# Broadcast loads of the embedding rows in a CIN tower: two 64-partition halves of 2 KB rows, or 128 partitions of 8 KB runs

## Chip, cores and metric

The kernel runs on one core of one Trainium2 chip. The metric is the device time of one execution in microseconds (us), taken as the median of three runs. Each engine of the core has an instruction stream of its own: TensorE (PE in the profile; its weight loads are PEld), VectorE (DVE), ScalarE (ACT), GpSimd (POOL) and SyncE (SP, whose queue only issues transfers here). Transfers between device memory and the on-chip memory of 128 partitions run on 16 DMA engines.

## What is computed

A recommender tower for a batch of 512 samples. Thirty-two embedding rows of 16 numbers are gathered per sample; three layers of a compressed interaction network (CIN) follow, and a small perceptron makes one score of each sample. Cut to what matters:

```python
e = jnp.stack([tbl_f[ids[:, f]] for f in range(32)], axis=1)      # (512, 32, 16)
x0 = h = e
for i in range(3):
    z = (x0[:, :, None, :] * h[:, None, :, :]).reshape(B, 32 * G, 16)
    y = relu(einsum('oc,bce->boe', W[i], z) + b[i])               # 128 outputs
    x_keep, h = (y[:, :64], y[:, 64:]) if i != 2 else (y, y)
    xs.append(x_keep)
z = sum(concatenate(xs, axis=1), axis=2)                          # (512, 256)
h = relu(concatenate([z, dense_ctx], axis=1) @ W_top1 + b_top1)
h = relu(h @ W_top2 + b_top2)
y = h @ W_top3
```

In layers 1 and 2, G is 64, so each contracts over 32 x 64 = 2048 products, one for each pair of a field of x0 and a row of h.

## The kernel before, in words

The batch goes in 16 chunks of 32 samples; 32 samples times 16 embedding places make 512 columns, so one field of one chunk is a row of 512 floats, 2 KB. For each chunk POOL gathers the embeddings (`gather`, line 276; eight indirect transfers), SP stores them to a scratch tensor in device memory, `x0_dram` (`store_x0`, line 220; 32 fields and 16 of them repeated), and loads them back in the arrangements that the layers want.

- Layer 0 takes `rest_rot` and `rot` (`load_rot`, line 227): four transfers, whose source window begins with a dimension of 32 rows.
- Layers 1 and 2 take `xrep` (`load_xrep`, line 245): a tile of 128 partitions x 16 product tiles x 512 columns, 4 MB, for each of two buffers. Product tile j pairs h (64 rows, held twice, on both partition halves) with field 2j on partitions 0 to 63 and field 2j + 1 on partitions 64 to 127. So each field's row is repeated over 64 partitions. Four transfers fill it: for each of two parts (eight product tiles) and each half, 64 partitions by eight rows of 2 KB. In each, the outermost dimension of source and destination counts 64, and a partition's eight rows lie two rows apart in device memory.

SP's program (lines 259 to 262) is, for each chunk c: `store_x0(c)`, `load_rot(c)`, `load_xrep(c)`. The store waits for the gathers; `load_rot` waits for the store to land and for the last chunk's layer 0 to have used `rot`; `load_xrep` waits, from chunk 2 on, for layer 2 of chunk c - 2 to have used the buffer. After the last chunk SP issues the loads for the perceptron (lines 263 to 269) and the store of the scores (line 271). Ahead of the loop it issues thirteen transfers for indices and weights (lines 208 to 218).

DVE multiplies (`make_layer`, line 375): eight units of two product tiles per layer, each one instruction on 128 x 1024 floats (`multiply`, line 344). Before units 0 and 4 of layer 1 it waits for the two transfers of that part of `xrep`. Five of the units are fed to PE as they are ("P"), three are split in a high and a low part by ACT and POOL ("S"). PE accumulates 16 product tiles per layer (`cross`, line 480), in the order layer 1 of chunk c, layer 0 of chunk c + 1, layer 2 of chunk c. ACT brings the sums back with the bias and ReLU (`evacuate`, line 571). The order in every engine's stream is written out by hand.

The weights of layers 1 and 2 are laid out on the host (`_laid_out`, line 628; line 658), so that row p of product tile j belongs to the pair that partition p holds.

Of the kernel before, what the change touches and what calls it, by code (L numbers as in the profile page):

```python
# [12 lines left out]
P = 128  # L13
FIELDS = 32
EMB = 16
HALF = 64
COLS = 512
# [7 lines left out]
CROSS_TILES = FIELDS * HALF // P  # L25
UNIT = 2
UNITS = CROSS_TILES // UNIT
# [13 lines left out]
SPLIT_RING = 5  # L41
LAG = 2
LOW_LAG = 3
XREP_PARTS = 2


def kind_of(layer, c, k, chunks):

    if layer == 2 and c == chunks - 1 and KINDS[k] == "D":
        return "S"  # L50
    return KINDS[k]


def cin_tower(nc, ids, table, w0a, w0b, w0_rest, w1, w2, biases, dense,
# [10 lines left out]
    x0_dram = nc.dram_tensor("x0_rows", (chunks, ROWS, COLS), F32, kind="Internal").ap()  # L65
# [30 lines left out]
    with ExitStack() as ctx:  # L96
        def sb(name, shape, dt=F32):
            return ctx.enter_context(nc.sbuf_tensor(name, shape, dt))
# [4 lines left out]
        def sem(name):  # L103
            return ctx.enter_context(nc.semaphore(name))
# [7 lines left out]
        xrep = sb("xrep", [P, 2, CROSS_TILES, COLS])  # L112
# [63 lines left out]
        rot_loaded = [sem(f"rot_loaded{k}") for k in range(UNITS0)]  # L176
        xrep_loaded = [[sem(f"xrep_loaded_{'ab'[u]}{q}") for q in range(XREP_PARTS)] for u in range(2)]
        w0_folded = sem("w0_folded")
# [27 lines left out]
        @block.sync  # L206
        def _(sp):
            sp.dma_start(idx_local[:], ids).then_inc(ids_loaded, 16)
            sp.dma_start(w0_sb[:], w0a).then_inc(w0_loaded, 16)
            sp.dma_start(w0b_sb[:], w0b).then_inc(w0_loaded, 16)  # L210
            for part in range(3):
                sp.dma_start(w_rest[FIELDS * part:FIELDS * (part + 1), :], w0_rest).then_inc(w0_loaded, 16)
            sp.dma_start(bias_sb[:], biases).then_inc(bias_loaded, 16)
            for layer, w in ((1, w1), (2, w2)):
                sp.dma_start(w_whole[layer], w[:, PLAINS:UNITS]).then_inc(w_loaded[layer], 16)
                sp.dma_start(w_plain[layer][:], w[:, 0:PLAINS]).then_inc(w_loaded[layer], 16)
            sp.dma_start(dense_sb[:], dense).then_inc(dense_loaded, 16)
            sp.dma_start(top1d_sb[:], top1[2 * P:2 * P + EMB, :]).then_inc(dense_loaded, 16)

            def store_x0(c):  # L220
                u = c % 2
                sp.wait_ge(rows_gathered[u], 16 * LOOKUPS * (c // 2 + 1))
                rows = x0_dram[c].rearrange("f (s n) -> (f s) n", s=QUARTER)
                sp.dma_start(rows[0:P, :], gathered[:, u, :]).then_inc(x0_stored[u], 16)
                sp.dma_start(rows[P:ROWS * QUARTER, :], gathered[0:P // 2, u, :]).then_inc(x0_stored[u], 16)

            def load_rot(c):
                sp.wait_ge(x0_stored[c % 2], 32 * (c // 2 + 1))
                if c:
                    sp.wait_ge(rest_made, c)  # L230
                    sp.wait_ge(plain_made, plain_no[0, c - 1, UNITS0 - 1] + 1)
                at = x0_dram[c]

                def window(first_row, *dims):
                    return bass.AP(tensor=at.tensor, offset=at[first_row:first_row + 1, :].offset,
                                   ap=[[COLS * step, count] for step, count in dims] + [[1, COLS]])

                sp.dma_start(rest_rot[:], window(0, (1, FIELDS), (FIELDS // 2, 2))).then_inc(rest_loaded, 16)
                sp.dma_start(rot[:, 0, :], window(0, (1, FIELDS), (0, QUARTER))).then_inc(rot_loaded[0], 16)
                for k in range(UNITS0):  # L240
                    sp.dma_start(rot[:, 1 + UNIT * k:1 + UNIT * (k + 1), :],  # L241
                                 window(UNIT * k, (1, FIELDS), (PAIR_TILES, QUARTER), (1, UNIT))
                                 ).then_inc(rot_loaded[k], 16)

            def load_xrep(c):
                u = c % 2
                if c >= 2:
                    sp.wait_ge(plain_made, plains_to[2, c - 2])
                    sp.wait_ge(split_made, splits_to[2, c - 2])
                per = CROSS_TILES // XREP_PARTS  # L250
                for q in range(XREP_PARTS):
                    for half in range(2):
                        win = x0_dram[c][2 * per * q + half:2 * per * q + half + 1, :]
                        src = bass.AP(tensor=win.tensor, offset=win.offset,
                                      ap=[[0, HALF], [2 * COLS, per], [1, COLS]])
                        sp.dma_start(xrep[HALF * half:HALF * (half + 1), u, per * q:per * (q + 1), :],  # L256
                                     src).then_inc(xrep_loaded[u][q], 16)

            for c in range(chunks):
                store_x0(c)  # L260
                load_rot(c)
                load_xrep(c)
            sp.dma_start(top1_bias_sb[:], top1_bias).then_inc(top_loaded, 16)
            sp.dma_start(top2_bias_sb[:], top2_bias).then_inc(top_loaded, 16)
            sp.dma_start(top3_sb[:], top3).then_inc(top_loaded, 16)
            sp.wait_ge(plain_made, plains_to[2, chunks - 2])
            sp.wait_ge(split_made, splits_to[2, chunks - 2])
            sp.dma_start(top1_sb, top1[0:2 * P, :].rearrange("(t p) n -> p t n", t=2)).then_inc(top_loaded, 16)
            sp.dma_start(top2_sb, top2).then_inc(top_loaded, 16)
            sp.wait_ge(score_ready, 1)  # L270
            sp.dma_start(out, out_sb[:]).then_inc(out_stored, 16)
            sp.wait_ge(out_stored, 16)
# [50 lines left out]
        def _(dve):  # L323
# [51 lines left out]
            def make_layer(layer, c):  # L375
                dve.wait_ge(h_ready[layer - 1], 2 * (c + 1))
                for k in range(UNITS):
                    if layer == 1 and k % (UNITS // XREP_PARTS) == 0:
                        dve.wait_ge(xrep_loaded[c % 2][k // (UNITS // XREP_PARTS)], 32 * (c // 2 + 1))
                    make_unit(layer, c, k)  # L380
                    if k >= LAG and kind_of(layer, c, k - LAG, chunks) == "D":
                        make_low(layer, c, k - LAG)
                for k in range(UNITS - LAG, UNITS):
                    if kind_of(layer, c, k, chunks) == "D":
                        make_low(layer, c, k)
# [242 lines left out]
def _laid_out(inputs):  # L628

    import numpy as np  # L630

    f = {k: np.asarray(v) for k, v in inputs.items()}
    a = {}
    tables = [f[f"tbl_{i}"] for i in range(FIELDS)]
    starts = np.cumsum([0] + [t.shape[0] for t in tables[:-1]])
    batch = f["ids"].shape[0]
    chunks = batch // SAMPLES


    rows = f["ids"].T.reshape(FIELDS, chunks, QUARTER, LOOKUPS).transpose(0, 2, 1, 3).reshape(P, -1)  # L640
    offsets = np.repeat(starts.astype(rows.dtype), QUARTER * LOOKUPS).reshape(P, LOOKUPS)
    a["ids"] = np.concatenate([rows, offsets], axis=1)
    a["table"] = np.concatenate(tables, axis=0)


    w0 = f["L0_rec_W0"].reshape(P, FIELDS, FIELDS)
    g, k, t = np.meshgrid(np.arange(FIELDS), np.arange(QUARTER), np.arange(PAIR_TILES), indexing="ij")
    other = (g + PAIR_TILES * k + t) % FIELDS
    a["w0a"] = w0[:, g, other].reshape(P, P, PAIR_TILES).transpose(1, 2, 0)
    w0b = w0[:, other, g]  # L650
    w0b[:, :, 0, 0] = 0
    a["w0b"] = w0b.reshape(P, P, PAIR_TILES).transpose(1, 2, 0)

    g = np.arange(FIELDS)
    a["w0_rest"] = w0[:, g, (g + FIELDS // 2) % FIELDS].T
    for i in (1, 2):

        w = f[f"L0_rec_W{i}"].reshape(P, UNITS, UNIT, P).transpose(3, 1, 2, 0)
        a[f"w{i}"] = w[:, PLAIN_UNITS + SPLIT_UNITS]
    a["biases"] = np.stack([f[f"L0_rec_b{i}"] for i in range(3)], axis=1)  # L660
    a["dense"] = f["dense_ctx"].T
    a["top1"] = f["W_top1"]
    a["top1_bias"] = f["b_top1"].reshape(-1, P).T
    a["top2"] = f["W_top2"].reshape(-1, P, f["W_top2"].shape[1]).transpose(1, 0, 2)
    a["top2_bias"] = f["b_top2"].reshape(-1, P).T
    a["top3"] = f["W_top3"].reshape(-1, P).T
    return {k: np.ascontiguousarray(v) for k, v in a.items()}
# [16 lines left out]
```

## Time and profile before

| | |
|---|---|
| median of three runs | 536.05 us (535.31 to 537.02) |
| profiled execution, its own time | 537.88 us |
| DVE busy in it | 384.6 us, 72% |
| POOL busy in it | 385.3 us, 72% |
| ACT busy in it | 212.3 us, 40% |
| moved by DMA in it | 96.95 MB, 181 GB/s on average |
| mean granted TensorE clock | 0.987 of full speed |

A busy share is an average over the span. A busy PE is not PE at its peak. Transfers are listed at their issue, with the time until they have landed; their packets are counted by size. The share of the DMA engines' time is the sum of the packets' durations over 16 engines, and passes 1 slightly where packets overlap.

### The profile page before, as it was taken

The numbers are of one execution on the slowest core, as the hardware profiler recorded it, in microseconds if no ns is written. First come the engines' busy times: TensorE is split into PE (matmuls) and PEld (weight loads), VectorE is DVE, ScalarE is ACT, GpSimd is POOL, SyncE is SP. The second block draws the span as 40 slices with busy tenths as digits, with TensorE's granted clock in tenths as the row PEclk, the third lists the DMA queues.
The fourth block names the chain that finished last, engine by engine and source line by source line (L and its number), as shares of the span: only waits on it lengthen the run. The fifth ranks groups of instructions, "written<-read, shape, count | busy, mean of one in ns | idle before, by whom it ended". The sixth has DMA issues, their size and how long they took to land.

```text
span 536.1 us, 4217 instructions
## 1 busy us (share of the span) xinstructions
PE 496.0 (93%) x1412; PEld 267.2 (50%) x1412; DVE 384.6 (72%) x345; ACT 212.3 (40%) x270; POOL 385.3 (72%) x245
## 2 busy tenths in 40 slices
PE   0138999999999999999999999999999999999998
PEld 0014555555555455555555555555555555555452
DVE  1226779778797887878787978788796779795610
ACT  1212534435353534435353535453443535252303
POOL 6705887979686888879797888787897969555400
PEclk9988999999999999999999999999999999999899
DMA  6697979899796979797998979697979899794000
GB/s 214 154 206 200 200 166 232 161 226 194 195 212 183 215 186 202 184 224 144 244 185 221 201 197 225 172 210 193 208 168 209 166 237 188 183 211 115 1 0 0
DMA packets 51896, 96.95 MB, mean 181 GB/s; under 512 B 5409, under 2 KB 10753, under 8 KB 51874
## 3 DMA queue, kind: packets, MB, share of 16 engines
q1 hardware_dynamic: 47778, 95.62, 79.9%
q0 software_dynamic: 4096, 1.06, 1.7%
q8 instruction: 11, 0.18, 0.1%
q14 instruction: 11, 0.09, 0.1%
HBM read 95.09 MB, written 1.57 MB: 180 GB/s over the span
## 4 chain that ended last, share of the span: by engine, by line
DMA 52%; PE 15%; POOL 12%; DVE 8%; SPq 6%; issue 5%; ACT 1%
DMA xrep<-x_rows 40%; POOL gathered L280 10%; DMA gathered<-table,idx 8%; PE y L476 7%; DVE z_plain L345 4%; SPq L256 3%; DMA x_rows<-gathered 3%; DVE rest_whole L329 2%; POOL rest_parts L287 2%; DVE z_whole L345 1%; PE y L466 1%; SPq L241 1%; PE h L534 1%; PE y L453 1%; PE y L455 1%
## 5 line engine op out<-in xcount | busy, mean ns | idle before, releaser
L476 PE MATMUL y<-z_plain,w_plain 128*128 128x512 f32 x640 | 303.3, 596 | 9.6 <-DVE z_plain L345 9.6
L296 POOL TENSOR_TENSOR z_low<-z_whole,z_high 128x1024 fp32r<-128x1024 f32 x96 | 225.8, 2377 | 66.2 <-ACT z_high L549 66.0
L345 DVE TENSOR_TENSOR z_plain<-xrep,h 128x1024 f32<-128x1024 f32 x160 | 190.4, 1213 | 81.8 <-DMA xrep<-x_rows 47.1
L476 PEld LDWEIGHTS y<-z_plain,w_plain 128*128 128x128 f32 x640 | 121.2, 190 | 105.1 <-issue 89.8
L549 ACT ACTIVATE z_high<-z_whole 128x1024 fp32r<-128x1024 f32 x96 | 101.3, 1055 | 156.2 <-DVE z_whole L345 156.2
L280 POOL DMA_INDIRECT gathered<-table,idx x128 | 130.8, 1022 | 36.9 <-issue 36.6
L345 DVE TENSOR_TENSOR z_whole<-xrep,h 128x1024 f32<-128x1024 f32 x96 | 116.3, 1211 | 0.2 <-POOL z_low L296 0.2
L453 PE MATMUL y<-z_high,w_high 128*128 128x512 f32 x192 | 100.9, 525 | 0.0
L466 PE MATMUL y<-z_low,w_high 128*128 128x512 f32 x192 | 97.7, 590 | 2.3 <-POOL z_low L296 2.3
L439 PE MATMUL y<-z_plain,w_sb 128*128 128x512 f32 x128 | 59.6, 608 | 25.2 <-DVE z_plain L338 25.2
L455 PE MATMUL y<-z_high,w_low 128*128 128x512 f32 x192 | 75.7, 394 | 0.0
L546 ACT ACTIVATE h<-y,bias_sb 64x512 f32<-64x512 f32 x64 | 41.7, 652 | 71.9 <-PE y L466 62.2
L338 DVE TENSOR_TENSOR z_plain<-rot 128x1024 f32<-128x1024 f32 x32 | 41.4, 1302 | 28.2 <-DMA rot<-x_rows 28.2
L466 PEld LDWEIGHTS y<-z_low,w_high 128*128 128x128 f32 x192 | 36.2, 191 | 50.4 <-issue 41.7
L549 ACT ACTIVATE rest_parts<-rest_whole 32x512 fp32r<-32x512 f32 x48 | 30.2, 629 | 52.6 <-DVE rest_whole L329 51.8
L439 PEld LDWEIGHTS y<-z_plain,w_sb 128*128 128x128 f32 x128 | 24.5, 193 | 51.1 <-issue 47.9
L453 PEld LDWEIGHTS y<-z_high,w_high 128*128 128x128 f32 x192 | 36.5, 190 | 22.9 <-issue 11.1
L455 PEld LDWEIGHTS y<-z_high,w_low 128*128 128x128 f32 x192 | 36.4, 190 | 19.8 <-issue 11.8
L287 POOL TENSOR_TENSOR rest_parts<-rest_whole,rest_parts 32x512 fp32r<-32x512 f32 x16 | 28.0, 1752 | 19.3 <-ACT rest_parts L549 19.2
L546 ACT ACTIVATE kept<-y,bias_sb 64x512 f32<-64x512 f32 (+1 forms) x48 | 32.8, 683 | 20.6 <-PE y L466 19.8
L329 DVE TENSOR_TENSOR rest_whole<-rest_rot 32x512 f32<-32x512 f32 x16 | 29.2, 1827 | 5.0 <-DMA rest_rot<-x_rows 5.0
L396 DVE TENSOR_REDUCE sums<-kept 128x32 f32<-128x512 f32 x16 | 10.8, 673 | 9.9 <-ACT kept L546 9.9
(27 smaller groups left out, 70.7 us busy)
## 6 DMA issues: line engine op xcount, KB each, us to landing
xrep<-x_rows SPq DMA_DIRECT2D x64, 1024.0 KB, 17.8
rot<-x_rows SPq DMA_DIRECT2D x32, 512.0 KB, 5.6
rot<-x_rows SPq DMA_DIRECT2D x16, 256.0 KB, 3.1
gathered<-table,idx POOLq DMA_INDIRECT x128, 8.5
rest_rot<-x_rows SPq DMA_DIRECT2D x16, 128.0 KB, 2.1
w_plain<-w SPq DMA_DIRECT2D x2, 640.0 KB, 7.3
x_rows<-gathered SPq DMA_DIRECT2D x16, 64.0 KB, 2.0
xrep<-top SPq DMA_DIRECT2D x2, 512.0 KB, 8.6
```

Source lines behind the costliest of these rows:

```text
L280: nc.gpsimd.indirect_dma_start(out=gathered[:, u, q * EMB:(q + 1) * EMB], out_offset=None, in_=table, in_offset=bass.IndirectOffsetOnAxis( ...
L296: nc.gpsimd.tensor_tensor(out=z_low[:, no % SPLIT_RING, :, :], in0=z_whole[:, whole_no[layer, c, k] % WHOLE_RING, :, :], in1=z_high[:, no ...
L329: nc.vector.tensor_tensor(out=rest_whole[:], in0=rest_rot[:, 1, :], in1=rest_rot[:, 0, :], op=ALU.mult).then_inc(rest_made, 1)
L338: nc.vector.tensor_tensor(out=z_plain[:, no % PLAIN_RING, :, :], in0=rot[:, 1 + UNIT * k:1 + UNIT * (k + 1), :], in1=rot[:, 0:1, :].to_bro ...
L345: return nc.vector.tensor_tensor(out=to, in0=xrep[:, c % 2, UNIT * k:UNIT * (k + 1), :], in1=h[layer - 1][:].unsqueeze(1).to_broadcast([P, ...
L439: last = nc.tensor.matmul(acc[:], w0_sb[:, UNIT * k + t, :], z_plain[:, no % PLAIN_RING, t, :], start=k + t == 0, stop=False)
L453: nc.tensor.matmul(y_of(layer, c)[:], w_high[layer][:, j, t, :], z_high[:, no % SPLIT_RING, t, :], start=False, stop=False)
L455: nc.tensor.matmul(y_of(layer, c)[:], w_low[layer][:, j, t, :], z_high[:, no % SPLIT_RING, t, :], start=False, stop=False)
L466: last = nc.tensor.matmul(y_of(layer, c)[:], w_high[layer][:, j, t, :], z_low[:, no % SPLIT_RING, t, :], start=False, stop=end and t == UN ...
L476: last = nc.tensor.matmul(y_of(layer, c)[:], w_plain[layer][:, j, t, :], z_plain[:, no % PLAIN_RING, t, :], start=k + t == 0, stop=False)
L546: return nc.scalar.activation(dst, src, ACT.Relu, bias=bias)
L549: return nc.scalar.activation(dst, src, ACT.Copy)
```

## The change

Product tile j now pairs h with field j on partitions 0 to 63 and with field 16 + j on partitions 64 to 127. The rows that a partition wants lie side by side in device memory, four rows of 2 KB in one run of 8 KB. `xrep` comes in four parts of four product tiles, each by one transfer to all 128 partitions: the source window is 2 (halves, 16 rows apart) x 64 (the same run again) x 2048 floats, the destination 128 partitions x 2048 floats. The bytes are the same, 1 MB a transfer and 4 MB a chunk. Each part has its own semaphore, so DVE waits before units 0, 2, 4 and 6 of layer 1, for one transfer each. The weights are arranged on the host to suit.

```diff
-XREP_PARTS = 2
+XREP_PARTS = 4
...
                 per = CROSS_TILES // XREP_PARTS
                 for q in range(XREP_PARTS):
-                    for half in range(2):
-                        win = x0_dram[c][2 * per * q + half:2 * per * q + half + 1, :]
-                        src = bass.AP(tensor=win.tensor, offset=win.offset,
-                                      ap=[[0, HALF], [2 * COLS, per], [1, COLS]])
-                        sp.dma_start(xrep[HALF * half:HALF * (half + 1), u, per * q:per * (q + 1), :],
-                                     src).then_inc(xrep_loaded[u][q], 16)
+                    win = x0_dram[c][per * q:per * q + 1, :]
+                    src = bass.AP(tensor=win.tensor, offset=win.offset,
+                                  ap=[[CROSS_TILES * COLS, 2], [0, HALF], [1, per * COLS]])
+                    sp.dma_start(xrep[:, u, per * q:per * (q + 1), :].rearrange("p j n -> p (j n)"),
+                                 src).then_inc(xrep_loaded[u][q], 16)
...
                     if layer == 1 and k % (UNITS // XREP_PARTS) == 0:
-                        dve.wait_ge(xrep_loaded[c % 2][k // (UNITS // XREP_PARTS)], 32 * (c // 2 + 1))
+                        dve.wait_ge(xrep_loaded[c % 2][k // (UNITS // XREP_PARTS)], 16 * (c // 2 + 1))
...
-        w = f[f"L0_rec_W{i}"].reshape(P, UNITS, UNIT, P).transpose(3, 1, 2, 0)
+        w = f[f"L0_rec_W{i}"].reshape(P, 2, CROSS_TILES, HALF).transpose(1, 3, 2, 0).reshape(P, UNITS, UNIT, P)
```

## Rows read from the trace of the kernel before

**Rows 1.** The page: its head, and PE's busy time (us, share, instructions).

```profile
span 536.1 us, 4217 instructions
...
PE 496.0 (93%) x1412; PEld 267.2 (50%) x1412; DVE 384.6 (72%) x345; ACT 212.3 (40%) x270; POOL 385.3 (72%) x245
```

**Rows 2.** Waits of PE, whole span: us in total, times, longest.

```profile
PE y L439 <- DVE z_plain L338: 25.2, 2, 24.9
PE y L476 <- DVE z_plain L345: 9.6, 2, 7.8
```

**Rows 3.** Windows of 30 us from 50 to 498 us: sum over fifteen windows.

```profile
sum 448.00, PE 445.75 PEld 244.07 DVE 359.06 ACT 191.68 POOL 355.20; mean PE 29.72 PEld 16.27 DVE 23.94 ACT 12.78 POOL 23.68
```

**Rows 4.** The chain that ended last, by engine.

```profile
DMA 52%; PE 15%; POOL 12%; DVE 8%; SPq 6%; issue 5%; ACT 1%
```

**Rows 5.** Waits of DVE, whole span: for xrep.

```profile
DVE z_plain L345 <- DMA xrep<-x_rows: 47.1, 17, 8.7
```

**Rows 6.** DMA issues: tile, count, KB each, median us to landing.

```profile
xrep<-x_rows SPq DMA_DIRECT2D x64, 1024.0 KB, 17.8
rot<-x_rows SPq DMA_DIRECT2D x32, 512.0 KB, 5.6
rot<-x_rows SPq DMA_DIRECT2D x16, 256.0 KB, 3.1
...
rest_rot<-x_rows SPq DMA_DIRECT2D x16, 128.0 KB, 2.1
...
x_rows<-gathered SPq DMA_DIRECT2D x16, 64.0 KB, 2.0
...
x_rows<-gathered SPq DMA_DIRECT2D x16, 32.0 KB, 2.5
...
score<-out_sb SPq DMA_DIRECT2D x1, 2.0 KB
```

**Rows 7.** The page's DMA packets by size, and POOL's own queue.

```profile
DMA packets 51896, 96.95 MB, mean 181 GB/s; under 512 B 5409, under 2 KB 10753, under 8 KB 51874
...
q0 software_dynamic: 4096, 1.06, 1.7%
```

**Rows 8.** DMA packets from 533 to 537 us, where only the score store runs.

```profile
DMA packets 2, 0.00 MB, mean 1 GB/s; under 512 B 1, under 2 KB 1, under 8 KB 2
```

**Rows 9.** Windows: engines' busy time, then PE clock, DMA share, GB/s.

```profile
3.00:4.00 1.00, 0.00 (x0) 0.00 (x0) 0.00 (x0) 0.00 (x0) 0.71 (x2) 1.00 1.03 386
8.00:9.00 1.00, 0.00 (x0) 0.00 (x0) 0.00 (x0) 0.00 (x0) 0.69 (x2) 1.00 1.04 408
55.00:73.00 18.00, 17.70 (x50) 9.20 (x50) 14.88 (x13) 8.82 (x11) 15.69 (x13) 1.00 1.07 203
79.00:82.00 3.00, 3.00 (x11) 1.78 (x10) 3.00 (x3) 0.68 (x1) 2.25 (x1) 1.00 1.01 335
```

**Rows 10.** Timeline of SP from 33 to 53 us: start, us, line, transfer.

```profile
33.34 0.48 SPq L225 DMA_DIRECT2D x_rows<-gathered  x1
46.88 0.32 SPq L238 DMA_DIRECT2D rest_rot<-x_rows  x1
...
47.82 1.25 SPq L241 DMA_DIRECT2D rot<-x_rows  x2
49.12 3.34 SPq L256 DMA_DIRECT2D xrep<-x_rows  x4
```

**Rows 11.** The chain in order of time (start, us): first xrep load; tail.

```profile
22.35 24.16 DMA xrep<-x_rows
...
498.39 3.63 PE z_psum L503 x8
```

**Rows 12.** Timelines of DVE and PE from 37 us, and one window's clock.

```profile
37.49 1.22 DVE L345 TENSOR_TENSOR z_plain<-xrep,h 128x1024 f32<-128x1024 f32 x1 [8.66 <-DMA xrep<-x_rows]
...
38.85 3.52 PE L476 MATMUL y<-z_plain,w_plain 128*128 128x512 f32 x4 [7.76 <-DVE z_plain L345]
...
37.00:40.00 3.00, 1.15 (x2) 0.66 (x3) 2.51 (x3) 0.13 (x1) 0.00 (x0) 0.50 1.07 202
```

## The prediction

> **What bounds the kernel now.** I read the page's busy times first, then PE's waits, then windows, and only then the chain. PE is busy 496.0 of 536.1 us [rows 1]. It waits 25.2 us for the first product of layer 0 and 9.6 us for two products of layer 1 [rows 2]; both waits for layer 1 lie in the first 50 us, since from 50 to 498 us PE is busy 445.75 of 448.00 us [rows 3]. So PE bounds the middle, and only the start has something to give. The chain says otherwise at first sight: DMA has 52% of it [rows 4], and DVE waits 47.1 us for `xrep` in 17 waits [rows 5]. But DVE has slack: its waits do not reach PE after the start. The transfers take most of the time they have, about 24 us [rows 11] of some 30 us a chunk (448 us are about fifteen of the sixteen chunks), so they are the next bound, with little room.
>
> **On how many DMA engines a transfer runs.** This decides the case, so I work it out from packet counts. By lines 208 to 271 and the issue view, there are 179 transfers from SP: 64 of `xrep`, 48 of `rot`, 16 of `rest_rot`, 32 stores of rows [rows 6], 18 of weights, indices and biases and one of scores. Of all packets, 5409 are under 512 B [rows 7]. Four tiles (the biases and `top3`) have 128 rows of 8 to 16 B: 512. The 128 gathers left 4096 packets in POOL's queue [rows 7] for 1.05 MB, 16 data packets of 512 B and 16 small ones each: 2048 small. What is left is 5409 - 512 - 2048 = 2849 = 178 x 16 + 1. So 178 transfers close with 16 small packets, one from each engine, and one with a single one. That one is the store of the scores: alone in its window, it left two packets, one of 2 KB and one small [rows 8]. It ran on one engine.
>
> What sets the two apart in the code is the outermost dimension. Both sides of the 178 have an outermost count that 16 divides (16, 32, 64, 128; `rot` has 32 at the source and 128 at the destination); the scores have one row. The changed transfer is the first whose source begins with a dimension of 2, against 128 partitions at the destination. If the work is shared out by a factor common to the two outermost counts, two engines get it, and fourteen get none. No row shows a count between 1 and 16, and a single row of 2 KB could hardly be split, so the rows fit this reading but do not prove it.
>
> The Trainium skill (DMA: Bandwidth & Descriptors, the section on why a DMA increments its semaphore by 16 and not by 1) states that rule: the transfer is split over the largest number of engines, up to 16, that divides both sides' slowest dimension above 1. The section Rules for kernel authors of that page warns of an outermost dimension under 16. By the rule the sum is the forecast below; were all transfers split in 16, it would be the first rival.
>
> **The change part by part**, on two engines. Each engine gets, per chunk, four transfers x 64 runs x 8192 B = 2.097 MB of `xrep` in place of 0.262 MB.
>
> - Rate of an engine. The nearest rows by run length are the weight loads (up to 5 KB): 408 GB/s over 16 engines [rows 9], 25.5 GB/s each. Loads of `rot`, 4 KB runs, go at 335 GB/s [rows 9], 20.9 each. `xrep` itself, 2 KB runs repeated, goes at 203 [rows 9], 12.7 each; but 2 KB runs of the first weights go at 386 [rows 9], so the low rate is not one of short packets. It is of sixteen engines on one row, or on half of the partitions, and two engines at 51 GB/s together ask a quarter of what that row shows. I take 25.5, the row nearest by size and by lack of sharing: 2.097 MB / 25.5 GB/s = 82.2 us a chunk. As bounds I keep 20.9 (100.2 us) and, since no row has an engine alone, 28 as an estimate a tenth above the best row (74.8 us).
> - What cannot overlap. SP issues the next chunk's store early, but it lands only when `xrep` is through: the store issued at 33.34 lets `rest_rot` go at 46.88 [rows 10], right after `xrep` landed at 22.35 + 24.16 = 46.51 [rows 11]. So per chunk: 0.37 us to the issue of `rest_rot`; 1.7 us to its first data (it lands after 2.1 us [rows 6], of which 0.4 are 128 KB at 335 GB/s); then `rest_rot` and `rot`, 1.44 MB at 335 GB/s, 4.3 us on all engines. `xrep` is issued 2.2 us after `rest_rot` [rows 10], within this, and follows at once. Together 6.4 us. The store adds 0.3 us, and the gathers 16 packets per engine at 36 ns (1.7% of 16 x 536.1 us over 4096 packets [rows 7]): 0.6 us.
> - One chunk then takes 82.2 + 6.4 + 0.3 + 0.6 = 89.5 us. All its computing, some 30 us at full clock [rows 3], lies beside the next loads. Even at the half clock that PE has after idling (0.50, the 1.2 GHz level [rows 12]) it is under 60 us.
> - Waits. DVE waits four times per layer 1 instead of twice, each for one transfer. These waits now hold up everything: behind them on DVE stand the next `rest_whole`, layer 0 and layer 2, and PE, ACT and POOL wait for those. SP still issues four transfers a chunk; its cost and the host's order of the weights add nothing beside 82 us.
> - Sum. First `xrep` landed: 22.35 [rows 11] + 82.2 + 0.6 = 105.2. The last, 15 chunks on: 1447.7. Then one product (1.22) and two units of four matmuls at half clock (3.52 each [rows 12]), 8.3; then what before ran from 498.39 [rows 11] to 536.1, 37.7. The loads for the perceptron, 1 MB behind the last `xrep` on all engines, take 3 us and hide there. Span 1493.7. The profiled execution took 537.88 us, 1.8 above its span, and the median 536.05, 1.8 below that: as a median, **1494 us**.
>
> An estimate from the same page of the Trainium skill (Specifications), about 27 GiB/s per engine, would give 72.3 us a chunk and a sum of 1335 us; no row here shows such a rate.
>
> **The rivals.**
> 1. **All 16 engines share it** (the change does what its words say), by runs and not by the outermost count. For it: 128 destination partitions are enough for sixteen, and POOL's and SP's other loads all use sixteen. Against: no transfer here has its source cut inside its second dimension. At 335 GB/s four parts land 3.1 us apart from 22.35 us on: 25.5, 28.6, 31.7, 34.9. DVE could use the first at 37.49 - 8.66 = 28.8 [rows 12], so its first waits vanish, PE's 9.6 us [rows 2] with them, and the four matmuls at half clock gain 1.8. In the middle PE has 2.25 us left to give. 536.05 - 11.4 = 525 us, faster. It decides as soon as a transfer uses eight engines or more: then a chunk's loads stay under 30 us.
> 2. **Two engines, at the old rate of 12.7 GB/s each**, if the repeat of one run is what is slow for a single engine. For it: the repeated rows are the slowest loads here [rows 9]. Against: the 386 GB/s row, and the share of two engines above. 165.1 us + 7.3 = 172.4 a chunk; 22.35 + 165.7 + 15 x 172.4 + 46.0 = 2820 us.
>
> **How the numbers follow.** Two engines at 20.9 to 28 GB/s: 0.84, by the packet counts and the shape of the source. Rival 1: 0.10. Rival 2 or another rate below 20.9: 0.05. No change beyond 0.3%, which is about what a measurement of this kernel can tell: 0.01. So faster 0.10, same 0.01, slower 0.89. At 28 GB/s a chunk is 74.8 + 7.3 = 82.1 and the sum 1375; at 20.9 it is 107.5 and the sum 1782, and with 4 us more a chunk for pauses where each of four transfers closes, 1846. Range 1375 to 1850, in which I see 0.80; both rivals lie outside.
>
> **What would show it.** Right: packets under 512 B fall by 64 x 14, from 5409 to 4513; GB/s near 51 and a DMA share near 0.13 in long stretches; `xrep` parts landing about 20 us apart; PE busy under 40% of the span, DVE's wait for `xrep` the largest, a chunk every 90 us. Wrong in the step that decides: 5409 small packets, and rates over 300 GB/s. Wrong in the rate: 4513, but another spacing of the parts. Wrong in the overlap: more than 7 us between the last packet of one `xrep` and the first of the next.

## The result, and the profile after

The changed kernel takes 1454.08 us (median of four runs, 1453.55 to 1454.55) against 536.53 us for the kernel before beside it: 2.709 times as long (interval 2.699 to 2.720). The page of the profiled execution (1453.66 us):

```profile
span 1451.9 us, 4248 instructions
...
PE 645.6 (44%) x1412; PEld 319.0 (22%) x1412; DVE 369.9 (25%) x345; ACT 210.6 (15%) x270; POOL 378.1 (26%) x245
...
DMA packets 26424, 96.95 MB, mean 67 GB/s; under 512 B 4513, under 2 KB 9857, under 8 KB 18210
```

The bytes are those of before. The packets under 512 B fell from 5409 [rows 7] to 4513, by 896 = 64 x 14: each of the 64 loads of `xrep` now closes on two engines instead of sixteen. One window shows the same in a stretch where `xrep` loads with only a store of rows, some 2 GB/s on average, beside it (engines' busy time, then PE clock, DMA share, GB/s):

```profile
60.00:100.00 40.00, 10.57 (x18) 5.15 (x18) 4.71 (x4) 2.11 (x2) 4.72 (x2) 0.59 0.13 55
```

A share of 0.13 is two engines of sixteen, fully busy; before it was 1.07 at 203 GB/s [rows 9]. The waits of DVE and PE (us in total, times, longest) answer to [rows 2] and [rows 5]:

```profile
DVE z_plain L346 <- DMA xrep<-x_rows: 855.8, 49, 18.9
...
PE y L477 <- DVE z_plain L346: 778.3, 64, 16.4
```

The 49 waits are not all: fifteen more, 125.7 us, are those for the first part of a chunk, which the same view lists under "issue". So the bound has moved from PE to these loads. DVE's timeline shows their rhythm: the first product after each of the last three parts of chunk 0, then after the last part of chunk 15.

```profile
63.93 1.22 DVE L346 TENSOR_TENSOR z_plain<-xrep,h 128x1024 f32<-128x1024 f32 x1 [17.34 <-DMA xrep<-x_rows]
...
83.70 1.22 DVE L346 TENSOR_TENSOR z_plain<-xrep,h 128x1024 f32<-128x1024 f32 x1 [17.41 <-DMA xrep<-x_rows]
...
103.48 2.35 DVE L346 TENSOR_TENSOR z_plain<-xrep,h 128x1024 f32<-128x1024 f32 x2 [17.43 <-DMA xrep<-x_rows]
...
1407.22 2.35 DVE L346 TENSOR_TENSOR z_plain<-xrep,h 128x1024 f32<-128x1024 f32 x2 [18.92 <-DMA xrep<-x_rows]
```

Parts land 19.8 us apart; an engine moves 0.524 MB of each, so 26.5 GB/s. Chunks follow each other every (1407.22 - 103.48) / 15 = 86.9 us: 79.1 of loading and 7.8 in which `xrep` does not load. SP's timeline shows where that pause begins:

```profile
59.33 19.38 SPq L224 DMA_DIRECT2D x_rows<-gathered  x1
78.76 0.51 SPq L225 DMA_DIRECT2D x_rows<-gathered  x1
103.84 0.32 SPq L238 DMA_DIRECT2D rest_rot<-x_rows  x1
...
131.21 35.97 SPq L224 DMA_DIRECT2D x_rows<-gathered  x1
```

The store of chunk 1 is issued by 79.3 us, and `rest_rot`, which waits for it to land, only at 103.84, right behind `xrep`, as before at 46.88 [rows 10]. The issues themselves now take long: the store of one chunk 19.38 us, that of the next 35.97, where one took 0.48 before [rows 10]. That SP is held while the two engines are behind fits this, as one part takes 19.8 us to load; no run tests it. After 1407.22, 44.7 us of computing remain.

### The profile page after: what moved, and what is told of

The parts are those of the page before. It is cut to its first block, busy times and chain, and to the rows that moved or that the text cites. A ratio compares the mean times of both kernels' runs of the same rounds, so it can differ in the third digit from the quotient of the medians.

```text
span 1451.9 us, 4248 instructions
## 1 busy us (share of the span) xinstructions
PE 645.6 (44%) x1412; PEld 319.0 (22%) x1412; DVE 369.9 (25%) x345; ACT 210.6 (15%) x270; POOL 378.1 (26%) x245
## 2 busy tenths in 40 slices
DMA packets 26424, 96.95 MB, mean 67 GB/s; under 512 B 4513, under 2 KB 9857, under 8 KB 18210
## 4 chain that ended last, share of the span: by engine, by line
SPq 65%; DMA 28%; PE 3%; another core or an unknown queue 2%; issue 1%; POOL 0%; DVE 0%; ACT 0%
SPq L257 38%; DMA x_rows<-gathered 25%; SPq L224 25%; DMA xrep<-x_rows 3%; SPq L241 1%; PE y L477 1%; SPq L239 1%; PE h L535 0%; POOL gathered L281 0%; SPq L238 0%; PE z_psum L530 0%; PE z_psum L504 0%; PE z_psum L511 0%; PE y L467 0%
## 5 line engine op out<-in xcount | busy, mean ns | idle before, releaser
L477 PE MATMUL y<-z_plain,w_plain 128*128 128x512 f32 x640 | 420.3, 792 | 778.3 <-DVE z_plain L346 778.3
L477 PEld LDWEIGHTS y<-z_plain,w_plain 128*128 128x128 f32 x640 | 149.6, 246 | 936.8 <-DVE z_plain L346 728.2
L454 PE MATMUL y<-z_high,w_high 128*128 128x512 f32 x192 | 119.5, 622 | 0.6 <-ACT z_high L550 0.5
L467 PE MATMUL y<-z_low,w_high 128*128 128x512 f32 x192 | 119.4, 707 | 0.0
L288 POOL TENSOR_TENSOR rest_parts<-rest_whole,rest_parts 32x512 fp32r<-32x512 f32 x16 | 20.7, 1292 | 268.1 <-ACT rest_parts L550 268.1
L456 PE MATMUL y<-z_high,w_low 128*128 128x512 f32 x192 | 84.3, 439 | 0.0
L467 PEld LDWEIGHTS y<-z_low,w_high 128*128 128x128 f32 x192 | 44.8, 233 | 62.9 <-issue 60.7
L454 PEld LDWEIGHTS y<-z_high,w_high 128*128 128x128 f32 x192 | 45.2, 235 | 38.1 <-ACT z_high L550 23.2
L456 PEld LDWEIGHTS y<-z_high,w_low 128*128 128x128 f32 x192 | 43.5, 227 | 26.3 <-issue 18.2
L446 PE MATMUL y<-rest_parts,w_rest_parts 96*128 96x512 f32 x16 | 12.8, 799 | 0.0
```

What stands on the lines that cost most here:

```text
L454: nc.tensor.matmul(y_of(layer, c)[:], w_high[layer][:, j, t, :], z_high[:, no % SPLIT_RING, t, :], start=False, stop=False)
L456: nc.tensor.matmul(y_of(layer, c)[:], w_low[layer][:, j, t, :], z_high[:, no % SPLIT_RING, t, :], start=False, stop=False)
L467: last = nc.tensor.matmul(y_of(layer, c)[:], w_high[layer][:, j, t, :], z_low[:, no % SPLIT_RING, t, :], start=False, stop=end and t == UN ...
L477: last = nc.tensor.matmul(y_of(layer, c)[:], w_plain[layer][:, j, t, :], z_plain[:, no % PLAIN_RING, t, :], start=k + t == 0, stop=False)
```

## The experiments

All kernels start from the changed one; the code shows only the lines that matter. Rates of `xrep` are read in windows in which only small transfers, under 8 GB/s together, run beside it (26 to 32 us, or 40 to 50 us where eight or fewer engines work); the columns are those of [rows 9].

**The merge undone, the rest kept.**

```diff
-ap=[[CROSS_TILES * COLS, 2], [0, HALF], [1, per * COLS]]      # one load, 128 partitions
+ap=[[0, HALF], [1, per * COLS]]                               # two loads, 64 partitions each
```

> The pairing (j, 16 + j) and the 8 KB runs are kept, the merge is undone: each part comes in two transfers of 64 partitions, whose outermost counts are 64 on both sides. Theory (the engines are counted by the outermost dimension): sixteen engines again, 5409 + 64 x 16 = 6433 packets under 512 B, over 200 GB/s while xrep loads, 524 to 537 us. Rival (one run read 64 times is what is slow, however many engines read it): each transfer still reads one 8 KB run 64 times, so about 53 GB/s or less and 1450 us or more, with 6433 small packets.

Measured: 530.86 us against 535.93, 0.992 (0.988 to 0.996). Packets, then the window:

```profile
DMA packets 28344, 96.96 MB, mean 183 GB/s; under 512 B 6433, under 2 KB 11777, under 8 KB 20130
```

```profile
26.00:32.00 6.00, 5.05 (x8) 1.81 (x6) 1.23 (x1) 0.88 (x2) 0.00 (x0) 1.00 1.02 218
```

6433 small packets and 218 GB/s: sixteen engines, though each transfer reads one run 64 times. The whole loss is in the merge, and the rival of repeated reading is out. What is left of the change (the pairing, 8 KB runs, four parts in place of two) comes to less than 1%: PE's wait for layer 1 falls from 9.6 us [rows 2] to 4.4. Which of the three does it was not separated.

**The count of groups raised.** With G groups of 128 / G partitions, 32 / G rows apart, each pair of a field and a row of h still occurs once, as `x0_dram` holds 16 of its 32 rows twice:

```diff
-ap=[[CROSS_TILES * COLS, 2], [0, HALF], [1, per * COLS]]
+ap=[[FIELDS // GROUPS * COLS, GROUPS], [0, P // GROUPS], [1, per * COLS]]
...
-w = f[f"L0_rec_W{i}"].reshape(P, 2, CROSS_TILES, HALF).transpose(1, 3, 2, 0).reshape(P, UNITS, UNIT, P)
+p, j = np.meshgrid(np.arange(P), np.arange(CROSS_TILES), indexing="ij")
+pair = (p // (P // GROUPS) * (FIELDS // GROUPS) + j) % FIELDS * HALF + p % HALF
+w = f[f"L0_rec_W{i}"].T[pair].reshape(P, UNITS, UNIT, P)
```

> One transfer of 128 partitions for each part as in the change, but the source begins with 4 groups of 32 partitions, 8 rows apart (the pairs of field and row of h are dealt out anew, weights to match). Theory: four engines, 5409 - 64 x 12 = 4641 small packets, xrep at about 106 GB/s, parts 9.9 us apart, a chunk every 47 us, about 815 us. Rival (sixteen engines in any case and the two repeated runs slow): 5409 small packets; four runs in place of two would give a like rate, so the packet count decides.

Measured: 894.9 us (one run). Packets and window:

```profile
DMA packets 26552, 96.95 MB, mean 109 GB/s; under 512 B 4641, under 2 KB 9985, under 8 KB 18338
```

```profile
40.00:50.00 10.00, 4.98 (x8) 2.35 (x8) 2.35 (x2) 1.06 (x1) 2.35 (x1) 0.67 0.28 112
```

The count, 4641, and the rate are as expected: four engines. The time is 80 us over the expectation, about 5 us a chunk. It lies mostly in the loading of a chunk's first part, which the window above does not show; here is one that does:

```profile
186.00:196.00 10.00, 9.45 (x26) 4.30 (x25) 9.93 (x10) 5.41 (x8) 8.29 (x7) 1.00 0.30 71
```

The four engines are as busy, 0.30 of sixteen, but move 71 GB/s. By the packets' times in the trace, the first part of a chunk takes 13.9 us in the median and the last one 11.2; the two between come in 9.9 to 10.0, as expected. That makes the 5 us. Why the start is slow stays open.

> As with 4 groups, but 8 groups of 16 partitions, 4 rows apart. Theory: eight engines, 5409 - 64 x 8 = 4897 small packets, xrep at up to 212 GB/s, parts 5 us apart, 20 us of loading and 7.5 us of pause a chunk, 27 us, just under what PE needs (29.7 us): 525 to 545 us. Rival: 5409 small packets.

Measured: 672.57 us (median of four runs, 663.0 to 682.5), far outside what was expected. Packets and window:

```profile
DMA packets 26808, 96.95 MB, mean 145 GB/s; under 512 B 4897, under 2 KB 10241, under 8 KB 18594
```

```profile
40.00:50.00 10.00, 4.55 (x9) 2.10 (x8) 3.34 (x3) 1.06 (x1) 2.36 (x1) 0.83 0.53 147
```

4897 small packets: eight engines, as the theory has it. But all of them together reach 147 GB/s, 18 each and not 26. The count of engines settles the loss of the change, yet not every rate.

> As with 4 groups, but 16 groups of 8 partitions, 2 rows apart: what the change says, on all engines. Theory: sixteen engines, 5409 small packets, xrep at 335 to 400 GB/s, a chunk's loads in 10.5 to 12.5 us; DVE's waits at the start go, PE's 9.6 us with them, and the middle stays bound by PE: 522 to 530 us against 536.5. Rival (the loads of before were never behind PE's waits at the start, or faster loads slow DVE and POOL): 533 us or more.

Measured: 532.24 us against 535.93, 0.993 (0.989 to 0.996), just over the 522 to 530 us expected; 5409 small packets, and this window:

```profile
26.00:32.00 6.00, 4.20 (x8) 1.55 (x6) 1.33 (x2) 1.71 (x3) 0.00 (x0) 1.00 1.03 222
```

Sixteen engines, but 222 GB/s instead of 335 and more, 14 each. Something besides the count holds eight and sixteen engines down.

**Repeated reading or writing?** Three kernels load `xrep` from 128 different runs of the embedding table; layers 1 and 2 then get other numbers.

```diff
-ap=[[FIELDS // GROUPS * COLS, GROUPS], [0, P // GROUPS], [1, per * COLS]]
+ap=[[17 * per * COLS, 8], [per * COLS, 16], [1, per * COLS]]       # far8
+ap=[[9 * per * COLS, 16], [per * COLS, 8], [1, per * COLS]]        # far16
+ap=[[per * COLS, P], [1, per * COLS]]                              # far128
```

> xrep is filled with 128 different runs of 8 KB from the embedding table (8 groups of 16 runs) instead of the chunk's rows, so layers 1 and 2 get other numbers; transfers, sizes and eight engines as with 8 groups, which gave 672.6 us and about 140 GB/s. If reading a few runs again and again is what holds eight engines at 17.5 GB/s each: 26 GB/s each, 210 GB/s, parts 5 us apart, 525 to 545 us. If the limit is in the engines or where they write: 140 GB/s again, parts 7 to 8 us apart, 660 to 685 us.

> As with eight engines and the table, but 16 groups of 8 runs: layers 1 and 2 get other numbers, sixteen engines. 16 groups of the chunk's own rows gave 220 to 229 GB/s. If repeated reading is the limit: 335 GB/s or more while xrep loads. If the engines or the writing side are: 220 to 229 GB/s again. The time stays within 524 to 536 us either way, since PE binds.

> As with sixteen engines and the table, but the source is one dimension of 128 runs, as the weight loads have it; layers 1 and 2 get other numbers. Weight loads of that form went at 408 GB/s. If repeated reading is the limit: the same as with 16 groups of the table, 335 GB/s or more. If the way 128 partitions are dealt to the engines is: 335 or more here, and 220 to 229 with 16 groups.

Measured: 681.96, 531.42 and 527.38 us, one run each; the windows of the three in this order:

```profile
40.00:50.00 10.00, 5.50 (x10) 2.49 (x8) 2.35 (x2) 1.06 (x1) 2.60 (x2) 0.66 0.51 118
```

```profile
26.00:32.00 6.00, 4.39 (x8) 1.35 (x6) 1.44 (x2) 1.52 (x3) 0.00 (x0) 1.00 1.05 220
```

```profile
26.00:32.00 6.00, 4.48 (x8) 1.57 (x6) 1.03 (x2) 1.43 (x3) 0.00 (x0) 1.00 1.01 415
```

Different runs do not help: 118 and 220 GB/s where repeated ones gave 147 and 222. The averages of the two pages are 143 GB/s with different runs and 145 with repeated ones, so the 118 is no loss of its own. The same 128 partitions with a source of one dimension of 128 load at 415. So the limit goes with the form of the source, 16 x 8 or 128, and not with repeated reading. That the form acts through the partitions that each engine gets is an inference; no run shows which engine writes where.

> As with 16 groups, but 32 groups of 4 partitions, 1 row apart; the result is whole. Sixteen engines by theory, 5409 small packets. If repeated reading is the limit, each run is read 4 times in place of 8 and the rate rises over 229 GB/s; if not, 220 to 229 again. Time 525 to 533 us as with 16 groups (PE binds).

Measured: 528.08 us against 535.79, 0.987 (0.982 to 0.991); 5409 small packets.

```profile
26.00:32.00 6.00, 5.46 (x8) 1.93 (x7) 0.78 (x1) 0.51 (x1) 0.00 (x0) 1.00 1.02 417
```

The rate rose from 222 to 417 GB/s, more than the expectation tied to repeated reading, which the table kernels had ruled out meanwhile. Groups of four partitions do what 128 single rows do.

> The 32 groups, which loaded at about 410 GB/s, with each part cut back in two transfers of 64 partitions (16 groups of 4 each): the same runs, sixteen engines, 6433 small packets, result whole. If it is the half of the partitions that holds a transfer down (sixteen engines writing into 64 partitions): 205 to 235 GB/s while xrep loads, as in the kernel before and with halves of one run. If it is an outermost count of 16 or fewer groups on the reading side: also about 220. If neither: about 410 GB/s. Time 526 to 533 us, PE binds.

Measured: 531.42 us against 536.62, 0.987 (0.981 to 0.993).

```profile
26.00:32.00 6.00, 4.64 (x8) 1.67 (x6) 1.23 (x1) 1.30 (x2) 0.00 (x0) 1.00 1.02 226
```

Cut to 64 partitions, the same groups fall to 226. By itself this cannot part the half from the count of 16 groups; but halves of one run, with an outermost count of 64, gave 218 too, so a transfer into 64 partitions is held there with either count.

**The run length alone.** The loads of a part are cut into four of one 2 KB row each, on two engines (rows2) and with 32 groups (rows32).

```diff
+for j in range(per * q, per * (q + 1)):
+    win = x0_dram[c][j:j + 1, :]
...
-    ap=[..., [1, per * COLS]]
+    ap=[..., [1, COLS]]
```

> The change with its four transfers of 8 KB runs cut into sixteen of 2 KB rows: two engines still (4897 small packets), only the run length undone. If the run length matters little: an engine keeps 24 to 26.5 GB/s, a chunk of 87 to 96 us, 1450 to 1590 us. If short runs cost a lone engine much: 20 GB/s or less, over 1850 us.

> The 32 groups with 2 KB rows: sixteen transfers of 256 KB, sixteen engines, 8481 small packets, result whole. If the run length matters little: 380 to 410 GB/s and 526 to 531 us, as with 8 KB runs. If the 8 KB runs were needed for the rate: near the 208 GB/s of the kernel before and 533 us or more. SP then issues twelve transfers more a chunk at 0.6 us, some 7 us, which its idle time covers.

Measured: 1518.88 us on two engines (one run), and 526.82 against 536.62 with 32 groups, 0.980 (0.975 to 0.984), the lowest ratio of all, though its interval overlaps that of groups32. Their windows, rows2 first:

```profile
40.00:50.00 10.00, 2.96 (x5) 1.45 (x5) 2.35 (x2) 1.06 (x1) 0.81 (x1) 0.50 0.13 50
```

```profile
26.00:32.00 6.00, 5.89 (x9) 2.53 (x9) 1.10 (x1) 0.00 (x0) 0.00 (x0) 1.00 1.06 389
```

Short rows cost two engines 65 us of 1454 and sixteen 417 - 389 = 28 GB/s, which PE hides. The 8 KB runs were not what the loads lacked. PE's wait for layer 1 in rows32, 9.6 us before [rows 2]:

```profile
PE y L478 <- DVE z_plain L347: 2.8, 1, 2.8
```

## Why the prediction held, and where it missed

- **What decides.** A source that begins with 2 runs on two engines: the small packets of the changed kernel (4513), of 4 groups (4641) and of 8 (4897) follow 64 loads x the outermost count to the packet, and the merge undone gives sixteen. The Trainium skill's rule (DMA: Bandwidth & Descriptors, on why a DMA increments its semaphore by 16 and not by 1) agrees with all four counts. The runs varied only the source's count, and only in powers of two.
- **The rate of an engine** was mis-sized a little: 25.5 GB/s was taken, 26.5 measured, 79.1 us a chunk in place of 82.2. Over 16 chunks that is 50 us, more than the whole miss of 1494 - 1454 = 40 us; the terms below took some of it back. The average of a window was the wrong reading: by the packets' times in the trace of before, a 5 KB packet of the weights took 196 ns, 26.1 GB/s, and a 4 KB packet of `rot` 159 ns, 25.8. So the lower bound of 20.9 was no engine's rate; its window also holds 64 GB/s of 2 KB rows. The prediction's estimate from the Trainium skill's figure (DMA: Bandwidth & Descriptors, Specifications), about 27 GiB/s or 29.0 GB/s, lay further off, and the measurement decides.
- **What cannot overlap**: 7.3 us a chunk in the sum, 7.8 measured, 8 us over 15 chunks the other way. The pause by itself was 6.4 in the sum. By the packets' times in the trace, 6.4 to 7.5 us lie between the last packet of one `xrep` and the first of the next, 6.8 in the median, so it grazes the limit of 7 us: four of the fifteen pauses pass it.
- **The tail**: 46.0 in the sum, 44.7 measured. The first `xrep` was ready at 103.5 against 105.2, although loading was 3.1 us shorter than forecast for a chunk: the first part of this first load took 21.0 us by its packets, not 19.8.
- **PE's share** was to be under 40% and is 44%. PE does the same matmuls, but in 645.6 us instead of 496.0: its granted clock, 0.59 in the window above where it idles between parts, was on average 0.70 of full speed. I had allowed for that in the tail and in the bound of 60 us a chunk, but not in this sign.
- **The first rival** had its price about right (525 us; 528.1 and 526.8 where sixteen engines load at 389 GB/s or more) but not its condition or its reason: eight engines do not keep a chunk under 30 us, since groups8 averages 145 GB/s and takes 672.57 us; and the high rate is not needed, as halves32 comes to 0.987 at 226 GB/s, as groups32 does at 417. Of PE's 9.6 us, 2.8 stay; with 32 groups DVE waits for the h that ACT makes (82.7 us in 17 waits) and no longer for `xrep`.
- **The second rival** is out: an engine alone on one repeated run moves 26.5 GB/s. Of the two causes that I named for the 203 GB/s of before, one row for sixteen engines falls, as the 32 groups cut in halves read several rows and stay at 226 GB/s; half of the partitions stands, with 218 and 226 in both kernels with halves.

## What to carry to other kernels

Look at the outermost dimension of both sides of a transfer before its run length: a source that begins with a small count takes the other engines out of play, however large its rows are. Count the small closing packets to see how many engines a transfer used. A DMA share of 1 does not mean full rate: it stood at 1.02 with 218 GB/s and with 417. Where one run goes to many partitions, deal out the work so that the source begins with 32 groups or more over all 128 partitions (32 and 128 were tried). Where another engine binds, as PE here, the rate of the loads buys little: the kernels with sixteen engines that compute the scores take 0.7 to 2% less time than the kernel before, and at 226 GB/s no more is gained or lost than at 417 (0.987 both).

## What the runs showed of the hardware that was not expected

- Sixteen engines have two levels here: 203 to 226 GB/s into 64 partitions, or into 128 in 16 groups of 8, and 389 to 417 GB/s into 128 in groups of four or single rows. All sixteen count as busy at either level; by the packets' times an 8 KB packet takes 311 ns at the high one, as on two engines in the changed kernel, and 570 to 600 at the low one. Whether the runs read are the same or different changes nothing (222 and 220, 417 and 415).
- The Trainium skill (DMA: Bandwidth & Descriptors, The descriptor swizzle) has each engine of a transfer into 128 partitions write its own port of the on-chip memory, and its Specifications give 435 GB/s for sixteen ports. An estimate from that is 218 GB/s for the eight ports of 64 partitions, and the kernels with halves lie near it (218 and 226; the second is 4% above, so it is no exact ceiling). That groups of 8 partitions put two engines on a port at a time would fit the 222 as well, but no run shows ports.
- Eight engines on groups of 16 partitions reach 147 and 118 GB/s in these windows, 15 to 18 each, where two engines keep some 26 each, and four do once a chunk's first part is in. The cause stays open; repeated reading is not it.
- With two engines SP needs up to 36 us to issue one transfer. No cost of that shows here, as the store lands only behind `xrep` in any case; a queue that also issued something urgent might pass it on, which no run tests.
